# Between two attentions: a fourth PSUM slot for the maxima taken ahead, other places for the filler matmuls and for sixteen tiles of moments

**Profiler page.** How to read it: one execution, slowest core, us unless ns; L and a number is a source line. 1 busy time by engine, 2 the same in 40 slices (tenths; PEclk the granted TensorE clock), 3 DMA queues, 4 the chain that set the end, 5 groups by cost and what they waited for, 6 DMA issues and landing times.

```text
span 1597.6 us, 38714 instructions
## 1 busy us (share of the span) xinstructions
PE 1522.4 (95%) x14772; PEld 686.2 (43%) x14772; DVE 1419.8 (89%) x2198; ACT 1234.2 (77%) x1698; POOL 397.1 (25%) x563
## 2 busy tenths in 40 slices
PE   7899999999999999998899999999999999989996
PEld 3344444444444444444233333333333333466774
DVE  6888888888888888998999999999999999497888
ACT  4677777677777666774898999899989999766776
POOL 3311111221112222223235242324332432120004
PEclk9999999999999999997999999999999999999998
DMA  5311101111110111002012000200030000000001
GB/s 149 75 39 41 38 23 41 40 39 39 38 39 22 39 39 40 22 15 53 1 42 54 14 17 21 54 16 18 15 81 15 15 30 1 1 8 8 14 14 53
DMA packets 46606, 52.98 MB, mean 33 GB/s; under 512 B 9279, under 2 KB 33551, under 8 KB 46482
## 3 DMA queue, kind: packets, MB, share of 16 engines
q1 hardware_dynamic: 45584, 50.05, 10.7%
q10 hardware_dynamic: 898, 1.22, 0.3%
HBM read 15.07 MB, written 10.49 MB: 16 GB/s over the span
## 4 chain that ended last, share of the span: by engine, by line
PE 65%; DVE 20%; ACT 9%; issue 3%; POOL 1%; ACTq 0%; POOLq 0%; DVEq 0%
DVE arena L2419 16%; PE psum L592 16%; PE psum L573 12%; ACT arena L2177 7%; PE psum L1932 6%; PE psum L535 5%; PE psum L1563 5%; PE psum L1530 4%; PE psum L631 3%; PE psum L1943 3%; PE psum L609 2%; PE psum L1918 1%; PE psum L555 1%; PE psum L556 1%; PE psum L557 1%
## 5 line engine op out<-in xcount | busy, mean ns | idle before, releaser
L2419 DVE TENSOR_REDUCE arena<-psum 128x2 f32<-128x1024 f32 x490 | 566.1, 1218 | 10.4 <-PE psum L1943 8.8
L2177 ACT ACTIVATE arena<-psum 128x512 f32<-128x512 f32 x980 | 519.6, 600 | 51.2 <-PE psum L1918 45.3
L754 ACT ACTIVATE arena<-psum 128x2048 f32<-128x2048 f32 (+1 forms) x160 | 273.2, 1708 | 156.5 <-PE psum L573 156.5
L1932 PE MATMUL psum<-arena 128*32 128x256 f32 x4096 | 328.7, 393 | 1.5 <-ACT arena L2197 0.2
L592 PE MATMUL psum<-arena,hs 128*64 128x512 f32 (+3 forms) x1536 | 276.4, 495 | 0.0
L1918 PE MATMUL psum<-arena 32*128 32x512 bf16 x1024 | 256.8, 387 | 0.8 <-DVE arena L2419 0.2
L858 POOL TENSOR_SCALAR_AFFINE_SELECT arena<-arena 128x512 f32<-128x512 f32 (+1 forms) x160 | 99.9, 643 | 533.0 <-ACT arena L754 532.9
L573 PE MATMUL psum<-arena 64*128 64x512 f16 (+3 forms) x2304 | 216.2, 325 | 2.1 <-DVE arena L909 1.6
L1943 PE MATMUL psum<-arena 32*128 32x512 bf16 x980 | 191.5, 387 | 19.6 <-DVE arena L2419 11.2
L592 PEld LDWEIGHTS psum<-arena,hs 128*64 128x64 f32 x1536 | 96.7, 136 | 157.7 <-issue 149.7
L573 PEld LDWEIGHTS psum<-arena 64*128 64x128 f16 x2304 | 96.9, 94 | 134.2 <-issue 34.0
(11 more groups left out here) (223 smaller groups left out, 2013.5 us busy)
## 6 DMA issues: line engine op xcount, KB each, us to landing
arena<-arena SPq DMA_DIRECT2D x30, 512.0 KB, 2.9
arena<-arena SPq DMA_DIRECT2D x46, 128.0 KB, 2.2
arena<-latent_q SPq DMA_DIRECT2D x64, 64.0 KB, 2.0
arena<-latent_k SPq DMA_DIRECT2D x64, 64.0 KB, 2.0
arena<-arena SPq DMA_DIRECT2D x60, 64.0 KB, 2.4
X<-in_L_attn_states SPq DMA_DIRECT2D x4, 512.0 KB, 4.4
latent_q<-arena SPq DMA_DIRECT2D x16, 96.0 KB, 2.3
latent_k<-arena SPq DMA_DIRECT2D x16, 96.0 KB, 2.4
```

The costliest lines, as they stand in the source:

```text
L754: nc.scalar.activation(probs[g], SC[:, :, 0:WIDTH[g]], ACT.Exp, scale=DH ** -0.5).then_inc(exp_done, 1)
L1932: last = nc.tensor.matmul(OT[ROWS * c:ROWS * (c + 1), h * HALF // 2:(h + 1) * HALF // 2], v_cols[par][:, kt, 2 * pr + i, :], e_probs[u % 4 ...
L2177: nc.scalar.activation(e_probs[u % 4][:, i * HALF:(i + 1) * HALF], ring(n, u, i), ACT.Exp, scale=KD ** -0.5).then_inc(e_done, 1)
L2419: nc.vector.tensor_reduce(half_tops[:, kh, qt, 2 * pr:2 * pr + 2], src.rearrange("p (i c) -> p i c", i=2), AX.X, ALU.max).then_inc(top_don ...
```

**Timings so far.**

| what | us |
|---|---|
| time, median of 3 runs (lowest to highest) | 1599.55 (1599.39 to 1603.34) |
| the profiled execution: its time, and its span | 1599.43, 1597.6 |
| busy in the span: PE, DVE, ACT, POOL | 1522.4, 1419.8, 1234.2, 397.1 |
| the taking ahead, first to last start of a matmul of L1291 | 724.1 to 754.6 |
| in it, L1291 idle before its matmuls, until DVE L1317 | 7.6 |
| VectorE idle before it adds the last output (L922, 740.62) | 1.49 |
| ten filler matmuls at the full clock (twenty records from 729.91) | 2.50 |
| starts of two reads by L2419 in group 0 at the lower clock | 762.94, 764.50 |
| starts of two quads on DVE (L1317), one behind the other | 741.77, 742.98 |
| first read of an item in group 0 by L2419 | 757.32 |
| start of the quad after the last output was added | 741.77 |
| granted clock 1.00 | until 738, 742 to 744, from 766 |
| granted clock 0.50 | 746 to 764 |

**Task.**

```python
x = x + _layernorm(_L0_attn_ref(_layernorm(x), ...))   # tanh(q), tanh(k), tanh(v), causal softmax, tanh(ctx @ Wo + bo)
x = x + _layernorm(_L0_ffn_ref(_layernorm(x), ...))
# inside _L0_ffn_ref, H = 16, KPH = 4
scores = jnp.einsum('bhsk,bhtk->bhst', Q[..., :KPH], K) / math.sqrt(KPH)
attn = jax.nn.softmax(scores, axis=-1)
ao = jnp.einsum('bhst,bhtv->bhsv', attn, V)
mla_out = concat([ao, 0]) @ o_w + o_b
# then a router over mla_out, the two best of 8 experts, gelu, and hs + 0.3 * moe_out
```

**Modification.** The slots become four; the fourth is the double bank that also holds the outputs (PJ), used only from item 12 on, once the last output was added. The table `AHEAD_AT` gives the slot of each item, and each matmul waits for the item that held its slot before. The filler between the last ten items is gone; sixteen filler matmuls now stand ahead of items 8 and 9, behind a wait for the last output but one to be added. VectorE takes six tiles of moments (`bn_stats`) ahead of the last output's addition and ten between the quads, not in the items of group 0; the query rows are lowered after the last quad, not before it. ScalarE's tanh of the ten left tiles comes after gap 5, not after gap 7.

```diff
-            maxima_ahead(pe, 6, 10)
+            maxima_ahead(pe, 6, 8)
+            pe.wait_ge(acc_added, N1 - 1)
+            keep_busy(pe, 16)
+            maxima_ahead(pe, 8, 10)
             output(N1 - 1, 1)
...
             quads_ahead(dve, 3, 4)
+            for t in range(2 * T, NORMED):
+                ahead.done(nc.vector.bn_stats(stats[:, t, :], X[:, t, :]))
             add_output(N1 - 1)
...
-        AHEAD = [bank(0, 2), bank(2, 2), bank(6, 2)]
+        AHEAD = [bank(0, 2), bank(2, 2), bank(6, 2), bank(4, 2)]
+        AHEAD_AT = [0, 1, 2] * 4 + [3, 0, 1, 2, 3, 0, 1, 3, 2, 0]
...
-                elif m >= 3 and m % 2 == 1:
-                    pe.wait_ge(gap_ready, (m - 3) // 2 + 1)
-                elif m >= 3:
-                    pe.wait_ge(top_done, tops_by(0, m - 3))
-                dst = AHEAD[m % 3]
+                elif m >= 3 and AHEAD_AT[m] in AHEAD_AT[:m]:
+                    held = max(x for x in range(m) if AHEAD_AT[x] == AHEAD_AT[m])
+                    if held % 2 == 0:
+                        pe.wait_ge(gap_ready, held // 2 + 1)
+                    else:
+                        pe.wait_ge(top_done, tops_by(0, held))
+                dst = AHEAD[AHEAD_AT[m]]
...
-            maxima_ahead(pe, 10, 14)
+            maxima_ahead(pe, 10, 12)
             pe.wait_ge(acc_added, N1)
-            for m in range(14, LEAD, 2):
-                keep_busy(pe, 2)
-                maxima_ahead(pe, m, m + 2)
+            maxima_ahead(pe, 12, LEAD)
+            pe.wait_ge(top_done, tops_by(0, LEAD - 3))
             turn_tops(0, 0)
...
-            differences_ahead(act, 4, 8)
+            differences_ahead(act, 4, 6)
             act.wait_ge(acc_added, N1)
             left = acc[:, NORMED:, :]
             nc.scalar.activation(left, left, ACT.Tanh, scale=1.0 / WSCALE).then_inc(left_tanh, 1)
-            differences_ahead(act, 8, LEAD // 2)
+            differences_ahead(act, 6, LEAD // 2)
...
-                        if j == 0:
-                            dve.wait_ge(left_tanh, 1)
-                        statistics(acc, NORMED + j)
-                    j -= 2
-                    if 0 <= j < LEFT:
-                        dve.wait_ge(d2, 2 * T + j + 1)
+                        dve.wait_ge(d2, 2 * T + NORMED - 2 * T + j + 1)
                         last = nc.vector.bn_aggr(left_mv[:, j, :], stats[:, NORMED + j, :])
...
-                    j = u - MOMENTS_AT
-                    if 0 <= j < NORMED - 2 * T:
-                        statistics(X, 2 * T + j)
...
-            quads_ahead(dve, 4, LEAD // 2 - 1)
-            lower_queries(0, 0)
-            quads_ahead(dve, LEAD // 2 - 1, LEAD // 2)
-            steps.n = 2 * T
+            def left_moments(first, end):
+                for t in range(first, end):
+                    statistics(acc, NORMED + t)
+
+            steps.n = NORMED
+            quads_ahead(dve, 4, 7)
+            dve.wait_ge(left_tanh, 1)
+            left_moments(0, 2)
+            quads_ahead(dve, 7, 8)
+            left_moments(2, 4)
+            quads_ahead(dve, 8, 9)
+            left_moments(4, 7)
+            quads_ahead(dve, 9, 10)
+            left_moments(7, LEFT)
+            quads_ahead(dve, 10, LEAD // 2)
+            lower_queries(0, 0)
```

More of the change, by code:

```diff
@@ L1181, in build @@
         LEFT_AT, LEFT_NORM_AT = 2, 18
-        MOMENTS_AT, LATER_MOMENTS_AT, ALL_MOMENTS_AT = 14, 8, 16
+        LATER_MOMENTS_AT, ALL_MOMENTS_AT = 8, 16
         LAST_MOMENTS_AT = 22
@@ L1305, in differences_ahead @@
                     act.wait_ge(top_done, k - 1)
-                nc.scalar.activation(gap[k % 2].rearrange("p i c -> p (i c)"), AHEAD[2 * k % 3], ACT.Abs).then_inc(gap_ready, 1)
+                nc.scalar.activation(gap[k % 2].rearrange("p i c -> p (i c)"), AHEAD[AHEAD_AT[2 * k]], ACT.Abs).then_inc(gap_ready, 1)
         def quads_ahead(dve, first, end):
@@ L1313, in quads_ahead @@
                 dve.wait_ge(mx_done, 2 * k + 2)
-                v, src = gap[k % 2], AHEAD[(2 * k + 1) % 3]
+                v, src = gap[k % 2], AHEAD[AHEAD_AT[2 * k + 1]]
                 for i, done in ((0, gap_half), (1, top_done)):
```

**Predicted.** PE was taken to bound the second half of the taking ahead, VectorE group 0. An earlier first read (2.8 us) and moments leaving group 0 gave 5 us at best, less 1 for the clock: 1595.6 us, range 1592.8 to 1599.0.

**Outcome.** The edit hardly moved the run time (-0.49%).

The changed kernel took 1594.29 us (median of 6 runs, 1593.5 to 1594.66), the kernel before 1600.94 us beside it (median of 6, 1599.15 to 1604.78). The ratio is 0.9951, with a 95% interval of 0.9935 to 0.9966: faster by 0.49%. The profiled execution took 1593.5 us with a span of 1591.7; the one before had a span of 1597.6. TensorE was busy for 1515.5 us (1522.4 before), VectorE for 1420.0 (1419.8): VectorE does the same work in less time, so for it the gain is in its waits.

What follows compares the result with a forecast made beforehand.

Steps and rivals of the forecast that it cites:

- the one that the prediction put first: Second half of the taking ahead: PE sets the pace, 1.89 us of matmuls plus 1.22 filler, about 3.0 us a quad.
- The first item of group 0: Start of group 0: its first item is read at about 754.5, not 757.32, 2.8 us earlier.
- The last output: Ahead of the last quads: sixteen fillers bring the last output about 1.6 us later, next quad at 743.4, not 741.77.
- The moments: VectorE: ten of 0.20 us go between quads; group 0 loses ten, 2.0 us, and 0.2 to 0.4 from six others.
- a lower clock that reaches further into the group: Group 0: without filler PE's lower clock may last longer, an item needing 1.57 us, not 1.2; 1 us taken off.
- strongest way to the other side: Into group 0: clock falls about 752 for twenty microseconds, fillers delay the last output 4 us; about 1601 us; slower 0.06.

**Why the prediction was right, and where its sizes were off.**

**The outcome and its main cause.** The prediction was 1595.6 us, a gain of 4 us, and 1594.29 was measured, 6.65 us under the 1600.94 of before. That is a ratio of 0.9951; the prediction had given a gain of over 0.3% a chance of 0.38 and a time within 0.3% one of 0.56. In the traces the change gained 4.69 us. They are counted from a copy on VectorE at which both kernels have done the same work (the mark) to a copy of outputs in the first items of group 1, and "the trace" below means this length. The main cause is the one that the prediction put first: before, TensorE set the pace of the last items taken ahead, as it worked at the lower granted clock (0.50, 1.2 GHz) and had filler matmuls among them. A pair of items was 1.89 us of matmuls and the filler 1.22, and pairs came 3.0 us apart, where VectorE needs 1.3, or 1.8 with moments between. With these fillers alone taken out of the kernel before, the gain in the trace was 3.15 us, and the kernel took 1595.52 us, a ratio of 0.9961 (0.9947 to 0.9975).

**It takes both, the filler and the low clock.** The prediction priced the filler at the lower clock only, and did not ask what it costs at the full one. With the filler put back into the changed kernel, the trace moved by 0.07 us: there TensorE kept the full clock until 753.1, a pair with its filler took 1.61 us, and VectorE's 1.80 covered it. So the same cost can be taken away in two ways: the filler's removal alone gave 3.15 us, and the other parts of the change with the filler kept gave 4.76 (82.83 - 78.07). The low clock alone costs little too. Without the sixteen fillers the changed kernel was at 0.50 from 743.7 to 760.8, and its quads still came 1.8 us apart. The sixteen fillers ahead of the last output don't hold the clock by themselves. Added alone to the kernel before, they held it through the last output; then TensorE had to wait 1.57 us for one of three slots, the clock fell at 745.0, and the trace was 2.00 us longer. Whether the fourth slot and the sixteen fillers together are what holds the clock with the filler kept, or the moments have a part in it, was not tried. The Trainium skill says in "TensorE: Matmul & The Clock Gate", Part 1, that a monitor switches this clock between two levels by how busy the engine has been recently. The traces agree for the fall: it came behind stretches in which the engine waited, 0.58 us busy of 2.00 in that run.

**The first item of group 0.** The prediction had it 2.8 us earlier; it was 3.15 us earlier. The last output was forecast 1.6 us later, by the sixteen fillers, and was 1.29 later. Taking them out of the changed kernel brought it only 1.09 earlier, since the output's own matmuls then ran at the lower clock (2.72 us for them, against 1.51), and of that 0.55 us was left at the end of the trace. So the sixteen fillers cost 0.55 us in all.

**The fourth slot.** The prediction gave it no term of its own. With three slots in the changed kernel the trace was 1.05 us longer: TensorE waited 1.66 us for a slot, and VectorE 0.62 us behind it.

**The moments.** The prediction had ten moments of 0.20 us on VectorE's path between the attentions and the same ten off its path in group 0. With all sixteen put back into group 0, its first read came 1.79 us earlier, and the end of the trace 0.34 us later: from the one to the other it took 49.09 us, against 46.96 in the changed kernel, so that their leaving gives 2.13 us there, near the 2.2 to 2.4 that was forecast. So this part is worth 0.34 us, and the forecast of nearly nothing net was right in kind.

**Group 0 and the clock.** Here a step failed that the sum hides. The prediction took 2.0 us of moments and 0.2 to 0.4 more off group 0, and set 1 us against it for a lower clock that reaches further into the group. Net that is 1.2 to 1.4 us, and 1.54 was measured, but not for that reason. The lower clock did not reach further: it lasted 7.2 us behind the first read (752.95 to 760.2), and 8.3 before (757.32 to 765.6). What took from the gain was the start of the group. The starts of its first six reads span 7.60 us (752.95 to 760.55), before 7.18 (757.32 to 764.50). The query rows are now lowered only after the last quad, and TensorE waits for them with the first scores:

```profile
753.09 0.61 PE L1926 MATMUL psum<-arena 32*128 32x512 bf16 x2 [0.99 <-DVE arena L2435]
```

ScalarE's first exponentials start 0.86 us behind the first read (753.81), and before they started 0.35 ahead of it (756.97). With the later lowering and the moments in group 0, from the first read to the end of the trace took 49.09 us; the three kernels with the earlier lowering, which also have their moments there, took 48.50 (before), 48.45 (without the filler) and 48.29 (with the sixteen fillers). That is 0.6 to 0.8 us, where the prediction had 1 us for the clock. These kernels differ in other parts too, and the later lowering was not tried alone, so that it is the reason is argued from the traces and not shown. The prediction's strongest way to the other side had the clock fall at about 752 and stay down for twenty microseconds; it fell at 749.9 and was back after 10.3.

**The sum.** The filler's removal, tried on the kernel before, gave 3.15 us of the 4.69. Tried on the changed kernel, the fourth slot gives 1.05 and the moments 0.34, and the sixteen fillers take 0.55. Added up that makes 3.99, and 0.70 us is not assigned. It is no proper division, as the parts act on one another: tried on the changed kernel, the filler's removal gives nothing (0.07 the other way). The orders of the lowering and of ScalarE's tanh were not tried.

**From 4.69 in the trace to 6.65 in the medians.** The prediction's range, 1592.8 to 1599.0, held the time, but its 4 us is short of the 6.65, and only 4.69 of that is traced to the change; that the time came 1.3 us from the forecast is in part luck. The mark itself came 1.22 us earlier in the trace after, in work that the change leaves alone. Three of the six runs before lie at 1599.15 to 1599.55, and 1594.29 is 5.1 us under their middle; the other three lie at 1602.33 to 1604.78, while none of the six runs after left 1593.5 to 1594.66. Four of the experiments' traces show a fall of the clock at the end of the last group, in code that the change doesn't touch, at a cost of 2.3 to 3.1 us. That the higher runs of the kernel before had it wasn't seen, as there is no trace of them. Whether the change makes it rarer stays open: the changed kernel with the moments put back, its trace only 0.34 us longer, had times near 1593.9 in three runs of ten and at 1597 to 1600 in seven.

**What to carry to other kernels.**

Filler matmuls that are to keep TensorE's clock up have to be read at both clocks: they are free while the clock is up and another engine sets the pace, and at the lower clock they become the pace. Look at the granted clock of the very stretch in which they stand; where it is 0.50 in spite of them and TensorE sets the pace, take them out. Look also at what follows a filler: here sixteen of them did not keep the clock up once TensorE had to wait 1.57 us for a slot.

**What the runs showed of the hardware.**

- The clock stays low while TensorE is busy. In the kernel before it was 0.50 from 745.1 to 765.6, and in 18 us of that (746 to 764) TensorE was busy for 17.29; in the changed kernel it was low for 10.3 us, in the one with the filler put back into it for 6.8 (753.1 to 759.9). The Trainium skill says on the page "TensorE: Matmul & The Clock Gate", Part 1, that activity releases the throttle. In these 18 us the records show the engine busy for 96% of the time and the clock stays at 0.50, so the trace doesn't bear this out by what it counts as busy, and the measured clock decides. The window of the kernel before (columns: stretch, its length, then busy time and count of PE, PEld, DVE, ACT and POOL, then the granted clock, DMA share and GB/s):

```profile
746.00:764.00 18.00, 17.29 (x90) 6.01 (x88) 11.97 (x27) 9.91 (x15) 7.57 (x14) 0.50 0.24 49
```

- The same work can meet another clock in another run. At the end of the last group TensorE was busy without a gap from 1360 to 1380 in all eight profiled kernels, and the clock fell there in four profiled runs of eight. The 22 exponentials then took 33.9 to 34.7 us, not 31.5 or 31.6. So a difference of 3 us between medians can come from a stretch that no edit touched, and only the trace tells.
